# Second edge convolution: half of the gathered rows come from PE, and the source node is split as 3 blocks by 9 groups

## The chip, the cores and the metric

The kernel runs on one core of a Trainium2 chip. The metric is the device time of one execution in microseconds. The engines are named as in the profile: PE (TensorE; PEld is its weight load), DVE (VectorE), ACT (ScalarE), POOL (GpSimd) and SP (SyncE, which only issues DMAs here). Each has its own instruction queue; they meet through semaphores alone.

## The reference

Four graph layers over 3125 nodes and 100,000 edges with 16 features, the edges sorted by their `dst`, each layer followed by a layer norm:

```python
x = layernorm(x + mean of edge_attr_16 over dst)
x = layernorm(x + L1(x))         # two edge convolutions
x = layernorm(x + L2(x))         # edge network: rows x[src], summed over dst
x = layernorm(x + L3(x))         # two graph convolutions: rows h[src], summed over dst

# second edge convolution of L1
w = relu(edge_attr_48 @ w1 + b1) @ w2 + b2           # per edge
s = s0[dst]; v = v0[dst]                             # rows gathered by dst
msg = s @ wa + (v . sh1) @ wb                        # 16 values per edge
node1 = mean of msg over src                         # scattered by src
```

## The kernel before, in words

The edges are padded to 98 supertiles of 1024 edges: 8 tiles of 128, an edge to a partition. The nodes are padded to 25 blocks of 128. The program has six stages, each a loop over supertiles or pairs: the mean (0 to 190 us), the first edge convolution (to 1310), the second (hidden rows from 1339, scatters to 2390), the edge network, and two graph convolutions (from about 3000). The order on each engine is written out by hand; semaphores with counts join the engines.

**One edge convolution** (`for l in range(2)` on each engine; `l` is 0 or 1), per supertile `s`, with two buffers `b`:

- SP loads the edge features (`load_eat`) and the indices (`load_idx`). POOL issues one indirect DMA per tile (`gather_half`, L485), which brings 128 rows of the node table into `gb`.
- PE computes the hidden rows (`hidden`, L801) and per tile the edge weights into PSUM (`weights`, L811; two matmuls of each go together). ACT applies Relu to the hidden rows (L579).
- DVE multiplies weights and gathered rows, two tiles at a time (`products_of`, L1182: the four products of a supertile are called P0 to P3 below), and reduces them to messages (`reduce_half`, L1190). In the second convolution it first forms `v . sh1` from the gathered rows: `vprod` (L1241), then a reduction (L1244) on which P0 waits.
- The scatter by `src` is a matmul. The node number is split as block + 5 times group: 5 blocks of 128 by 5 groups. ACT makes the block's one-hot, 640 columns, for 7 of the 8 tiles (`source_onehots`, L586 and L589), DVE for the last (L1259). DVE spreads the messages over the groups (`spread_half`, `big`, L1222) by the group's one-hot `oh_h`. PE multiplies the two, 5 matmuls per tile (`scatter_tile`, L795), into PSUM sums that stand through the whole loop.

PE's `step(s)` goes through four pairs of tiles: weights of the pair, then the scatter of two tiles of an earlier supertile; behind the third pair stands the hidden matmul of `s + 1`. DVE's `step(s)` runs P0, the first spread of `s - 1`, P1, the one-hots, a reduction, P2, the second spread, P3, a reduction.

**Windows.** Since `dst` is sorted, a supertile touches only one or two node blocks. `window_table` packs first block, last block and a running count into one number per supertile; `load_window` (L303) reads it into registers, and a loop with register bounds runs over the blocks. In the two graph convolutions (`p` is 3 and 4) ACT (L675, L680) and DVE (L1476) make the one-hots of a block that way, each for some of the tiles, and PE sums over them (L929, L933); L923 is a small closing matmul. PE gathers half of the rows there from the whole table (`gather_tiles`, L917).

## Time and profile before

| | |
|---|---|
| median of 3 runs | 3982.18 us (3972.01 to 3988.82) |
| the profiled execution, own time | 3973.7 us |
| its span, first to last instruction | 3971.9 us |
| busy in the span | PE 87%, PEld 73%, DVE 83%, ACT 73%, POOL 71% |
| mean granted TensorE clock | 0.943 of full speed |
| indirect DMAs: L485, L475 | 1568, 1029 |

A busy share is a mean over stages with different limits, so it says little of one stage. Each row of the trace has a line of the kernel before, an engine, an operation, and the tile written and those read, without buffer numbers. Matmuls overlap: a merged row's duration runs past the start of the next. "<-" names what ended the idle time ahead of an instruction; "issue" is time in which the engine waited for nothing that the profile shows.

### The profile page before, as it was taken

How to read it: one execution, taken by the hardware profiler on the slowest of the kernel's cores; microseconds unless marked ns; L12 is line 12 of the kernel's file. 1: busy time of each engine (PE TensorE's matmuls, PEld its weight loads, DVE VectorE, ACT ScalarE, POOL GpSimd, SP SyncE). 2: the span in 40 equal slices, each digit the busy share in tenths (PEclk: the TensorE clock that was granted, in tenths of full speed). 3: DMA queues.
4: the chain of work that ended last, by engine and by line, in shares of the span. 5: the costliest groups of instructions: out<-in, count | busy, mean ns of one | idle time of the engine just before them, and what ended most of it. 6: DMA issues, size and time to landing. Idle time of an engine off the chain costs nothing.

```text
span 3971.9 us, 107442 instructions
## 1 busy us (share of the span) xinstructions
PE 3446.6 (87%) x29290; PEld 2897.5 (73%) x29291; DVE 3299.7 (83%) x6445; ACT 2902.0 (73%) x3881; POOL 2804.3 (71%) x2743
## 2 busy tenths in 40 slices
PE   3569999999999699999999996888886888878887
PEld 3448888888888477777777776888875777767775
DVE  6789999999999688888888887888876887777776
ACT  2149999999999599999999994555533666646665
POOL 6557777777777477777777765777734777667774
PEclk9989999999999799999999997887877999989999
DMA  6011111111111321111111111111102322222221
GB/s 82 28 16 26 24 24 24 24 24 24 24 24 24 22 31 29 31 29 31 29 31 31 30 31 26 35 36 30 31 18 30 45 43 42 37 38 43 43 42 29
DMA packets 284088, 125.43 MB, mean 32 GB/s; under 512 B 178942, under 2 KB 258770, under 8 KB 284054
## 3 DMA queue, kind: packets, MB, share of 16 engines
q1 hardware_dynamic: 186838, 89.52, 9.9%
q0 software_dynamic: 83104, 29.07, 9.2%
q10 hardware_dynamic: 14112, 6.43, 0.7%
q8 instruction: 16, 0.26, 0.0%
q14 instruction: 18, 0.15, 0.0%
HBM read 123.01 MB, written 1.78 MB: 31 GB/s over the span
## 4 chain that ended last, share of the span: by engine, by line
PE 36%; POOL 24%; issue 21%; DVE 11%; DVEq 4%; DMA 3%; POOLq 0%; ACT 0%; SPq 0%; ACTq 0%
POOL gb L485 17%; PE ps L795 10%; PE ps L811 10%; POOL gb L475 7%; PE ps L917 6%; PE ps L866 2%; PE ps L801 2%; PE ps L709 2%; PE ps L933 2%; DVE rest L1072 1%; DMA eat<-vtab 1%; DVE oht L1451 1%; DVE xt L1182 1%; DMA gb<-table,idx 1%; PE ps L929 1%
## 5 line engine op out<-in xcount | busy, mean ns | idle before, releaser
L485 POOL DMA_INDIRECT gb<-table,idx x1568 | 1619.0, 1033 | 555.5 <-issue 449.5
L475 POOL DMA_INDIRECT gb<-table,idx x1029 | 1068.5, 1038 | 500.7 <-issue 442.9
L795 PE MATMUL ps<-big,oh 128*128 128x290 f32 (+1 forms) x7840 | 1265.7, 309 | 1.7 <-DVE big L1222 1.7
L795 PEld LDWEIGHTS ps<-big,oh 128*128 128x128 f32 x7840 | 1072.3, 191 | 124.2 <-DVE big L1222 2.2
L811 PE MATMUL ps<-w,ht 128*128 128x320 f32 x3136 | 1008.0, 444 | 111.6 <-DVE xt L1182 109.9
L586 ACT ACTIVATE oh<-iota_f,src_n 128x640 fp32r<-128x640 f32 x1372 | 1024.6, 815 | 0.0
L589 ACT ACTIVATE oh<-oh,ones 128x2560 fp32r<-128x2560 f32 (+1 forms) x392 | 849.3, 2167 | 12.8
L811 PEld LDWEIGHTS ps<-w,ht 128*128 128x128 f32 x3136 | 557.3, 191 | 371.8 <-DVE xt L1182 179.4
L1182 DVE TENSOR_TENSOR xt<-ps,gb 128x640 f32<-128x640 f32 x784 | 643.5, 821 | 77.3 <-PE ps L811 25.4
L675 ACT ACTIVATE rest<-rest,dst_f x1220 | 383.0, 389 | 318.0 <-PE ps L933 265.2
L1190 DVE TENSOR_REDUCE msg<-xt 128x80 f32<-128x1280 f32 (+1 forms) x392 | 580.9, 1482 | 0.0
L917 PE MATMUL ps<-tabb,oht 128*128 128x240 bf16 x4410 | 513.2, 276 | 49.7 <-DVE mk L1465 30.2
L917 PEld LDWEIGHTS ps<-tabb,oht 128*128 128x128 bf16 x4410 | 430.4, 101 | 99.5 <-DVE mk L1465 35.9
L1222 DVE TENSOR_TENSOR big<-parts,oh_h 128x1160 fp32r<-128x1160 f32 (+1 forms) x392 | 426.7, 1089 | 0.2
L1451 DVE TENSOR_SCALAR oht<-eat,pid_c 128x640 bf16<-128x640 f16 (+1 forms) x980 | 314.1, 386 | 100.9 <-DMA eat<-vtab 93.3
L1465 DVE TENSOR_TENSOR mk<-ps,oh_h 128x480 bf16<-128x480 f32 (+1 forms) x490 | 274.0, 597 | 76.3 <-PE ps L917 75.5
L866 PE MATMUL ps<-tabb,oht 128*128 128x80 bf16 x6615 | 301.2, 220 | 20.0 <-ACT oht L630 14.7
L866 PEld LDWEIGHTS ps<-tabb,oht 128*128 128x128 bf16 x6615 | 295.2, 112 | 22.4 <-issue 15.6
L579 ACT ACTIVATE ht<-ps,b 113x512 f32<-113x512 f32 x196 | 134.6, 687 | 161.5 <-PE ps L801 161.5
L709 PE MATMUL ps<-v,oh 128*128 128x96 f32 x1168 | 183.7, 322 | 71.7 <-DVE oh L1056 50.3
L709 PEld LDWEIGHTS ps<-v,oh 128*128 128x128 f32 x1168 | 175.7, 238 | 79.3 <-issue 79.1
L680 ACT ACTIVATE rest<-rest,ones x244 | 202.1, 828 | 30.1
(228 smaller groups left out, 2924.1 us busy)
## 6 DMA issues: line engine op xcount, KB each, us to landing
gb<-table,idx POOLq DMA_INDIRECT x2597, 2.4
eat<-in_eat SPq DMA_DIRECT2D x196, 192.0 KB, 2.5
eat<-vtab SPq DMA_DIRECT2D x98, 160.0 KB
eat<-vtab SPq DMA_DIRECT2D x49, 288.0 KB
eat<-vtab SPq DMA_DIRECT2D x98, 128.0 KB
rest<-in_edge_attr ACTq DMA_DIRECT2D x98, 64.0 KB, 1.9
idx<-in_src SPq DMA_DIRECT2D x245, 4.0 KB
idx<-in_dst SPq DMA_DIRECT2D x196, 4.0 KB, 1.6
```

Of the source, the lines that this page charges most:

```text
L475: nc.gpsimd.indirect_dma_start(out=(gb if p == 2 else gr)[:, b, t, 0:tabw[p]], out_offset=None, in_=tabs[p], in_offset=bass.IndirectOffset ...
L485: nc.gpsimd.indirect_dma_start(out=gb[:, b, t, 0:tabw[p]], out_offset=None, in_=tabs[p], in_offset=bass.IndirectOffsetOnAxis(ap=idx[:, b, ...
L586: nc.scalar.activation(oh5[:, b, t, :], iota_f[:, 0:CW], ACT.Abs, bias=src_n[:, bass.ds(s, 1), t]).then_inc(a_abs[l], 1)
L589: nc.scalar.activation(oh5[:, b, t0:t1, :], oh5[:, b, t0:t1, :].bitcast(F32), ACT.Relu, bias=ones[:, 0:1], scale=-1.0).then_inc(a_done[l], 1)
L709: mm = nc.tensor.matmul(out, oh_r[:, h, t, :], rhs_of(h, t), start=False, stop=False, skip_group_check=True)
L795: mm = nc.tensor.matmul(out, oh5[:, b, t, c * P:(c + 1) * P], big[:, b, t, 0:W], start=False, stop=False, skip_group_check=True)
L811: mm = nc.tensor.matmul(ps[:, WPAIR[l][t // 2 % 2] + c, 0:MJ * D], ht[:, b, (t // 2) * P:(t // 2 + 1) * P], w2[l][:, c, :], start=True, st ...
L866: mm = nc.tensor.matmul(ps[:, bank, u * AW:(u + 1) * AW], oht[:, k, c, e:e + P], tabk[:, c, part, :, :], start=(c + part == 0), stop=(c == ...
L917: mm = nc.tensor.matmul(ps[:, 5 + g, (t % 2) * GW:(t % 2 + 1) * GW], oht[:, b, c, t * P:(t + 1) * P], tabc[:, c, :, :], start=(c == 0), st ...
L1182: V.tensor_tensor(pv, wv, repeat(xin, 2, J_), ALU.mult).then_inc(p_done[l], 1)
L1190: V.tensor_reduce(msg[:, b, 4 * h:4 * h + 4, 0:J_], pv, AX.X, ALU.add).then_inc(r_done[l], 1)
L1222: V.tensor_tensor(big[:, b, 4 * h:4 * h + 4, 0:NH * MP[l]].rearrange("p t (h f) -> p t h f", h=NH), repeat(parts[l][:, b, 4 * h:4 * h + 4, ...
```

## The change

Only tiles 0 to 3 of the second edge convolution's supertiles are still gathered by POOL. For tiles 4 to 7 PE forms the rows as one-hot times table, over the one or two node blocks of the supertile: SP loads the edges' `dst` as a row broadcast over the partitions (`dr`), DVE compares it with the node numbers of a block (`window_onehots`, 512 columns), PE multiplies with three bf16 parts of the table (`window_rows`, 12 matmuls of 28 columns per block, into PSUM bank 4), and ACT copies the rows into `gb` (`copy_rows`). DVE builds the table's parts once ahead of the loop.

The source node of that convolution is split as 3 blocks by 9 groups: the block's one-hot has 384 columns and ACT makes all 8; the spread has 4 x 288 columns instead of 4 x 160; PE scatters with 3 matmuls per tile of 288, 256 and 256 columns instead of 5 of 160.

Some semaphores are shared. In the last two convolutions ACT, not PE, waits for DVE's one-hots of a block, ahead of its Relu, and PE waits for DVE's selected rows before the second group of `gather_tiles` rather than ahead of the scatter.

```diff
 NC = 5
 NH = NB // NC
 CW = NC * P
-AT = 7
+NCL = [NC, 3]
+NHL = [NH, 9]
+AT = [7, T]
+SBANK = [[0, 1, 2, 3, 4], [0, 1]]
+G1 = [9, 8, 8]
+SUM1 = [(0, 0), (1, 0), (1, 8 * 2 * D)]
+LD = [2, 1]
+HALVES = [2, 1]
+WT = T // 2
+WR = 4
 WPAIR = [[6, 6], [2, 6]]
 EH = 64
...
+        ohg = rest[:, OG0:OG0 + WR * WT * P // 2].bitcast(BF16).rearrange("p (r n) -> p r n", r=WR)
+        TG0 = OG0 + WR * WT * P // 2
+        tabg = rest[:, TG0:TG0 + NB * 3 * MF // 2].bitcast(BF16).rearrange("p (q k f) -> p q k f", k=3, f=MF)
+        DR0 = 2 * T * CW - 3 * WT * P - REST
+        dr = rest[:, DR0:DR0 + WT * P].bitcast(F16).rearrange("p (b n) -> p b n", b=2)
...
+                if p == 0:
+                    sp.wait_ge(s_drowv, 1)
+                    sp.dma_start(dtab, drow_v).then_inc(s_vtab, 16)
                 if p == 1:
+                    sp.wait_ge(s_vtab, 16)
+                    sp.wait_ge(s_accd, 2)
+                    for b in range(2):
+                        load_drow(b, b)
...
-                        for h in range(2):
+                        for h in range(HALVES[p]):
                             sp.wait_ge(gl_in[p][b][h], i * 16 * (T // 2))
                         load_idx(p, b, i * 2 + b)
+                        if p == 1:
+                            sp.wait_ge(p_done[1], i * 8 + (4 * b - 7))
+                            load_drow(b, i * 2 + b)
...
-                        for h in range(2):
+                        for h in range(HALVES[p]):
                             pool.wait_ge(p_done[p], i * 8 + (4 * b + 2 * h - 6))
                             gather_half(p, b, i + 1, h)
...
-                    t0, t1 = 4 * h, min(4 * h + 4, AT)
+                    t0, t1 = 4 * h, min(4 * h + 4, AT[l])
+                    cw = NCL[l] * P
                     for t in range(t0, t1):
-                        nc.scalar.activation(oh5[:, b, t, :], iota_f[:, 0:CW], ACT.Abs,
-                                             bias=src_n[:, bass.ds(s, 1), t]).then_inc(a_abs[l], 1)
-                    act.wait_ge(a_abs[l], s * AT + t1)
-                    nc.scalar.activation(oh5[:, b, t0:t1, :], oh5[:, b, t0:t1, :].bitcast(F32),
+                        nc.scalar.activation(oh5_l[l][:, b, t, 0:cw], iota_f[:, 0:cw], ACT.Abs,
+                                             bias=src_nl[l][:, bass.ds(s, 1), t]).then_inc(a_abs[l], 1)
+                    act.wait_ge(a_abs[l], s * AT[l] + t1)
+                    nc.scalar.activation(oh5_l[l][:, b, t0:t1, 0:cw], oh5_l[l][:, b, t0:t1, 0:cw].bitcast(F32),
                                          ACT.Relu, bias=ones[:, 0:1], scale=-1.0).then_inc(a_done[l], 1)
...
                     source_onehots(s, b, 1)
+                    if l == 1:
+                        if first and b == 0:
+                            copy_rows(0, 0, True)
+                        if not last:
+                            copy_rows(s + 1, 1 - b, first and b == 0)
+
+                def copy_rows(s, b, first):
+                    act.wait_ge(ge_done, s + 1)
+                    if not first:
+                        act.wait_ge(p_done[1], s * 4 - 4)
+                    nc.scalar.activation(gb[:, b, T - WT:T, 0:MF],
+                                         ps[:, 4, 0:32 * WT].rearrange("p (t f) -> p t f", f=32)[:, :, 0:MF],
+                                         ACT.Copy).then_inc(gc_done, 1)
 
                 if l == 0:
-                    act.wait_ge(s_hfill, 1)
-                    act.wait_ge(s_srct, 1)
+                    act.wait_ge(s_prep, 2)
                 if l == 1:
                     act.wait_ge(w_mm[0], NSUP * 4)
...
+                        act.wait_ge(od_ready[p], off + c + 1)
...
-                W = NH * MP[l]
+                W = NHL[l] * MP[l]
                 if l == 0:
                     pe.wait_ge(s_node, 1)
-                for bk in range(5 if l == 0 else 2):
+                for bk in SBANK[l] if l == 0 else SBANK[l] + [4]:
...
+                    pe.wait_ge(s_thirds, 2)
+                    pe.sem_inc(gc_done, 1)
+                    pe.sem_inc(og_used, BIAS + WR)
...
                         pe.wait_ge(l_done[l], s * 2 + 2)
-                    for c in range(NC):
-                        out = ps[:, c, 0:W] if l == 0 else ps[:, c // 3, (c % 3) * W:(c % 3 + 1) * W]
-                        mm = nc.tensor.matmul(out, oh5[:, b, t, c * P:(c + 1) * P], big[:, b, t, 0:W],
+                    for c in range(NCL[l]):
+                        bank, at, w = (c, 0, W) if l == 0 else SUM1[c] + (G1[c] * MP[1],)
+                        mm = nc.tensor.matmul(ps[:, bank, at:at + w], oh5_l[l][:, b, t, c * P:(c + 1) * P], big[:, b, t, 0:w],
                                               start=False, stop=False, skip_group_check=True)
                     mm.then_inc(sc_mm[l], 1)
 
...
                     if t % 2 == 1:
                         mm.then_inc(w_mm[l], 1)
+
+                def window_rows(s, b):
+                    pe.wait_ge(gc_done, s + 1)
+                    nc.tensor.matmul(ps[:, 4, 0:32 * WT], zeros[:, 0:P], zeros[:, 0:32 * WT], start=True, stop=False,
+                                     skip_group_check=True)
+                    lo, hi, off = load_window(pe, s)
+                    with pe.Fori(lo, hi) as c:
+                        c = nc.s_assert_within(c, 0, NB - 1, skip_runtime_bounds_check_because="a block index out of the window table")
+                        turn = pe.snap((off + c) & (WR - 1), min_val=0, max_val=WR - 1)
+                        pe.wait_ge(og_ready, off + c + 1)
+                        for t in range(WT):
+                            oh = ohg[:, bass.ds(turn, 1), t * P:(t + 1) * P].rearrange("p o n -> p (o n)")
+                            for part in range(3):
+                                mm = nc.tensor.matmul(ps[:, 4, 32 * t:32 * t + MF], oh,
+                                                      tabg[:, bass.ds(c, 1), part, :].rearrange("p o f -> p (o f)"),
+                                                      start=False, stop=False, skip_group_check=True)
+                        mm.then_inc(og_used, 1)
+                    nc.tensor.matmul(ps[:, 4, 480:512], zeros[:, 0:P], zeros[:, 0:32], start=False, stop=False,
+                                     skip_group_check=True).then_inc(ge_done, 1)
 
                 def step(s, b, n, first, last):
                     for g in range(T // 2):
...
+                        if l == 1 and g == 2 and not last:
+                            window_rows(s + 1, 1 - b)
 
                 hidden(0, 0, 1)
                 for b in range(2):
...
-                        pe.wait_ge(mk_done[p], s * 3 + (g + 1))
+                        if g < 2:
+                            pe.wait_ge(mk_done[p], s * 3 + (1, 3)[g])
...
-                    pe.wait_ge(mk_done[p], s * 3 + 6)
+                    if not ahead:
+                        pe.wait_ge(mk_done[p], s * 3 + 6)
...
                         pe.wait_ge(of_ready[p], off + c + 1)
-                        pe.wait_ge(od_ready[p], off + c + 1)
...
-                    V.tensor_tensor(big[:, b, 4 * h:4 * h + 4, 0:NH * MP[l]].rearrange("p t (h f) -> p t h f", h=NH),
-                                    repeat(parts[l][:, b, 4 * h:4 * h + 4, :].bitcast(F32), 2, NH),
-                                    bc(oh_h[:, b, 4 * h:4 * h + 4, :], MP[l]), ALU.mult).then_inc(o_done[l], 1)
...
+                    V.tensor_tensor(big[:, b, 4 * h:4 * h + 4, 0:NHL[l] * MP[l]].rearrange("p t (h f) -> p t h f", h=NHL[l]),
+                                    repeat(parts[l][:, b, 4 * h:4 * h + 4, :].bitcast(F32), 2, NHL[l]),
+                                    bc(oh_l[l][:, b, 4 * h:4 * h + 4, :], MP[l]), ALU.mult).then_inc(o_done[l], 1)
+
+                def window_onehots(s, b, n):
+                    dve.wait_ge(dr_in[b], n * 16)
+                    lo, hi, off = load_window(dve, s)
+                    with dve.Fori(lo, hi) as c:
+                        c = nc.s_assert_within(c, 0, NB - 1, skip_runtime_bounds_check_because="a block index out of the window table")
+                        turn = dve.snap((off + c) & (WR - 1), min_val=0, max_val=WR - 1)
+                        dve.wait_ge(og_used, off + c + 1)
+                        V.tensor_scalar(ohg[:, bass.ds(turn, 1), :].rearrange("p o n -> p (o n)"), dr[:, b, :],
+                                        node_g[:, bass.ds(c, 1)], None, ALU.is_equal).then_inc(og_ready, 1)
+
...
                     elif l == 1:
-                        dve.wait_ge(gl_in[p][b][1], n * 16 * (T // 2))
+                        dve.wait_ge(gc_done, s + 2)
...
                     products_of(s, b, 0, first)
+                    if l == 1 and not last:
+                        window_onehots(s + 1, 1 - b, n + b)
...
-                    if not first:
-                        dve.wait_ge(sc_mm[l], s * T)
-                    V.tensor_scalar(oh5[:, b, AT, :], iota_f[:, 0:CW], src_v[:, bass.ds(s, 1), AT], None,
-                                    ALU.is_equal).then_inc(l_done[l], 1)
+                    if AT[l] < T:
+                        if not first:
+                            dve.wait_ge(sc_mm[l], s * T)
+                        V.tensor_scalar(oh5[:, b, AT[l], :], iota_f[:, 0:CW], src_v[:, bass.ds(s, 1), AT[l]], None,
+                                        ALU.is_equal).then_inc(l_done[l], 1)
...
+                    link(V.tensor_scalar(src_h1[:, :, :], src_h1[:, :, :], ROUND, -ROUND, ALU.add, ALU.add))
+                    V.scalar_tensor_tensor(out=src_n1[:, :, :], in0=src_h1[:, :, :], scalar=float(cw1),
+                                           in1=src_f[:, :, :], op0=ALU.mult, op1=ALU.subtract).then_inc(s_thirds, 1)
+                    low = t2[:, :, 0:MF]
+                    link(V.tensor_copy(tabg[:, :, 0, :], tab[:, :, 0:MF]))
+                    link(V.tensor_tensor(low, tab[:, :, 0:MF], tabg[:, :, 0, :], ALU.subtract))
+                    link(V.tensor_copy(tabg[:, :, 1, :], low))
+                    link(V.tensor_tensor(low, low, tabg[:, :, 1, :], ALU.subtract))
+                    link(V.tensor_copy(tabg[:, :, 2, :], low))
+                    window_table(blk, win, NSUP)
+                    dve.sem_inc(s_thirds, 1)
                     link(V.tensor_scalar(rcs[:, :], rcs[:, :], float(MJ) ** -0.5, None, ALU.mult))
                     dve.wait_ge(s_row, 16)
                     link(V.tensor_copy(row_f, row_i))
```

On DVE, in the second convolution's loop: before, from the wait for the weights to the first spread of the step (`xt` is the product, `parts` the split messages).

```order
L1177 REGISTER_ALU [waits w_mm1]
L1182 TENSOR_TENSOR xt<-ps,gb 128x640 [waits r_done1]
L1208 CAST parts<-msg 128x4x16 [waits o_done1,r_done1]
L1221 REGISTER_ALU [waits m_lo1,l_done1]
L1222 TENSOR_TENSOR big<-parts,oh_h 128x4x160 [waits sc_mm1]
```

And now, from the same product on (`rest` holds the window's one-hot and the broadcast row; ISA rows and ALU rows are the sequencer's).

```order
L1282 TENSOR_TENSOR xt<-ps,gb 128x640 [waits r_done1]
L343 ISA [waits dr_in1]
L343 TENSOR_LOAD win
L343 ISA x2
L1329 REGISTER_ALU
L1329 UNCONDITIONAL_BRANCH
L1329 ISA
L1333 REGISTER_ALU [waits og_used]
L1333 ISA
L1333 TENSOR_SCALAR rest<-rest,node_g 128x512
```

Between P0 and the cast there now stand a register load, a loop entry and the one-hot of each block; the loop's branch, the cast and the spread follow.

On PE, the same loop, behind the scatter of the third pair: before, the hidden matmul and the weights of the fourth pair.

```order
L800 ISA [waits h_act1]
L801 MATMUL ps<-eat,w_1 128x512 [waits eat_in1_1]
L809 REGISTER_ALU
L811 MATMUL ps<-w_1,ht 128x320 [waits p_done1]
L811 MATMUL ps<-w_1,ht 128x320
L795 MATMUL ps<-big,oh 128x160 x10
```

And now, from the same wait on; 12 matmuls of 28 columns, the loop's branch and a closing matmul follow, and only then the weights of the fourth pair.

```order
L873 ISA [waits h_act1]
L874 MATMUL ps<-eat,w_1 128x512 [waits eat_in1]
L890 REGISTER_ALU
L891 MATMUL ps<-zeros 128x128 [waits gc_done]
L343 ISA
L343 TENSOR_LOAD win
L343 ISA x2
L894 REGISTER_ALU
L894 UNCONDITIONAL_BRANCH
L894 ISA
L901 ISA [waits og_ready]
L901 REGISTER_ALU
```

The window's matmuls now stand between the hidden rows and the weights on which DVE's last product of the step waits.

## Rows read from the trace of the kernel before

**Rows 1.** One stretch: its us, busy of PE, PEld, DVE, ACT, POOL; PEclk
```profile
1450.00:2350.00 900.00, 850.02 (x4998) 686.64 (x4996) 764.92 (x1379) 865.77 (x863) 690.03 (x690) 1.00 0.16 30
```

**Rows 2.** Groups of instructions, 1450 to 2430 us (busy, mean | idle before)
```profile
L485 POOL DMA_INDIRECT gb<-table,idx x708 | 708.7, 1001 | 215.8 <-issue 215.8
```

**Rows 3.** DVE in order of time, one period and more (start, duration)
```profile
1901.84 0.82 DVE L1182 TENSOR_TENSOR xt<-ps,gb 128x640 f32<-128x640 f32 x1
...
1906.98 0.32 DVE L1241 TENSOR_TENSOR vprod<-gb,rhat 128x96 f32<-128x96 f32 x1 [1.20 <-DMA gb<-table,idx]
...
1907.81 0.83 DVE L1182 TENSOR_TENSOR xt<-ps,gb 128x640 f32<-128x640 f32 x1 [0.23 <-DVE gb L1244]
...
1908.65 0.82 DVE L1222 TENSOR_TENSOR big<-parts,oh_h 128x640 fp32r<-128x640 f32 x1
...
1910.36 0.55 DVE L1259 TENSOR_SCALAR oh<-iota_f,src_v 128x640 fp32r<-128x640 f32 x1
1910.83 1.48 DVE L1190 TENSOR_REDUCE msg<-xt 128x64 f32<-128x1280 f32 x1
1912.22 0.82 DVE L1182 TENSOR_TENSOR xt<-ps,gb 128x640 f32<-128x640 f32 x1
```

**Rows 4.** Groups of instructions, first edge convolution, 300 to 1280 us
```profile
L1222 DVE TENSOR_TENSOR big<-parts,oh_h 128x1160 fp32r<-128x1160 f32 x179 | 243.2, 1359 | 0.0
```

**Rows 5.** Lines L303 and L1067 on DVE, 102.3 to 104.2 us (ns; starts)
```profile
L303 DVEq TENSOR_LOAD <-win x1: 311/311/311, 102.6 to 102.6; - x1
...
L1067 DVE TENSOR_SCALAR rest<-dst_f,rest x1: 569/569/569, 104.0 to 104.0; 128x16 f16 x1
```

**Rows 6.** DVE in order of time, first of the last two convolutions
```profile
3401.30 0.56 DVE L1476 TENSOR_TENSOR rest<-dst_f,rest  x1 [0.21 <-issue]
3402.51 0.56 DVE L1476 TENSOR_TENSOR rest<-dst_f,rest  x1 [0.65 <-issue]
3403.02 0.18 DVE L1445 TENSOR_TENSOR oh_h<-src_h,iota_f 128x20 f32<-128x20 f32 x1
3403.13 1.43 DVE L1451 TENSOR_SCALAR oht<-eat,pid_c 128x512 bf16<-128x512 f16 x5
```

**Rows 7.** The page's costliest groups
```profile
L680 ACT ACTIVATE rest<-rest,ones x244 | 202.1, 828 | 30.1
```

**Rows 8.** PE in order of time, first edge convolution
```profile
800.63 1.75 PE L795 MATMUL ps<-big,oh 128*128 128x290 f32 x10
802.22 1.24 PE L811 MATMUL ps<-w,ht 128*128 128x320 f32 x4
```

**Rows 9.** PE in order of time, second edge convolution
```profile
1909.63 1.48 PE L795 MATMUL ps<-big,oh 128*128 128x160 f32 x10
1910.95 1.06 PE L801 MATMUL ps<-eat,w 128*128 128x512 f32 x2
1911.85 1.24 PE L811 MATMUL ps<-w,ht 128*128 128x320 f32 x4
1912.68 1.04 PE L795 MATMUL ps<-big,oh 128*128 128x160 f32 x6
```

**Rows 10.** PE in order of time, first of the last two convolutions
```profile
3266.08 2.73 PE L917 MATMUL ps<-tabb,oht 128*128 128x240 bf16 x25
...
3274.89 0.47 PE L929 MATMUL ps<-gb,rest 128*128 128x48 bf16 x3 [0.97 <-issue]
...
3276.41 4.40 PE L917 MATMUL ps<-tabb,oht 128*128 128x240 bf16 x25
```

**Rows 11.** Groups of instructions on ACT, 1450 to 2430 us
```profile
L586 ACT ACTIVATE oh<-iota_f,src_n 128x640 fp32r<-128x640 f32 x626 | 467.5, 815 | 0.0
...
L589 ACT ACTIVATE oh<-oh,ones 128x2560 fp32r<-128x2560 f32 x90 | 219.0, 2433 | 2.9
```

**Rows 12.** DVE in order of time, start of the second edge convolution
```profile
1356.24 0.21 DVE L1231 TENSOR_TENSOR vprod<-gb,rhat 128x48 f32<-128x48 f32 x1 [10.63 <-DMA gb<-table,idx]
```

**Rows 13.** Line L1476, who waited for it (us, times)
```profile
  PE ps L929: 18.9, 19
```

113 lines of the change are left out of this document (81 added, 32 removed).

## The prediction

> **What bounds the kernel now.** I read the table of stretches first, then the groups of instructions of one stretch, then the engines in order of time inside it. The change works in the second edge convolution. In its middle, 1450 to 2350 us [rows 1], ACT, PE and DVE are busy 96, 94 and 85 per cent and the granted clock is 1.00, so a busy share names no bound. The groups do: POOL issues one gather after another, 708 of them, and its own time and the issue time ahead of each make (708.7 + 215.8) / 708 = 1.306 us per gather [rows 2]. Eight per supertile are 10.45 us. That is the period, as DVE shows in order of time [rows 3]: the product (L1182) that starts at 1901.84 comes again at 1912.22, 10.38 us later. In each period DVE stands 1.20 us at `vprod`, released by the gather's DMA. Nothing else on DVE stands still except 0.23 us behind its own reduction. So POOL bounds this stage, and DVE has 10.38 - 1.20 = 9.18 us of its own work in it. The question is what is second, and what the change does to the second.
>
> **Removed.** Four of the eight gathers: POOL falls to 4 x 1.306 = 5.2 us per supertile and is no longer near the bound. DVE's wait of 1.20 us goes if the rows of tiles 4 to 7 come in time. DVE also loses the one-hot of tile 7 (L1259): 1910.36 to 1910.83, 0.47 us [rows 3].
>
> **Added on DVE, where I expect the end of the period.**
> - The spread (`big`, twice per supertile) grows from 640 to 1152 columns. The first convolution has it at 1160 columns: 1.36 us [rows 4], against 0.82 us [rows 3]. 2 x 0.53 = +1.06 us (0.53 for the eight columns less).
> - The group one-hot has 72 columns for 40: an estimate of +0.03 us.
> - The window one-hot stands between the first product P0 and the spread. Before, P0 at 1907.81 is followed by the spread at 1908.65, 0.84 us [rows 3]. Now the sequencer, which has only just been let past the wait for DVE's reduction, issues P0 and then a register load, register arithmetic and a loop entry, and only then the one-hot. The trace has such a sequence in the first stage: load at 102.6, the loop's first instruction at 104.0 [rows 5], 1.4 us, with a wait of its own inside. Where the load was issued earlier, the loop entry left a gap of 0.21 us behind the instruction ahead of it [rows 6]. So the one-hot starts 0.83 + 0.21 = 1.04 us (load hidden) to 1.45 us after P0. I take 1.45, since the rows of the order put the load directly behind P0. From the loop's last instruction to the next instruction behind the loop took 0.51 us (3402.51 to 3403.02), and the one-hot of 512 columns 1.43 / 5 = 0.29 us [rows 6], so it fits inside that 0.51. With an estimate of 0.1 for the small cast the spread starts 1.45 + 0.5 + 0.1 = 2.05 us after P0: +1.21 us.
>
> A supertile in one node block: 9.18 - 0.47 + 1.06 + 0.03 + 1.21 = 11.01 us of DVE, against 10.38. That is +0.63 us, over 97 periods **+61 us**.
>
> **Supertiles in two blocks.** L680 ran 244 times in two convolutions [rows 7], so 122 windows for 98 supertiles: 24 have two. The second pass costs DVE 3402.51 - 3401.30 = 1.21 us [rows 6]. PE has to follow it: spread end at 2.05 + 1.36 = 3.4 us after P0, six scatters of 256 to 288 columns (ten of 290 take 1.59 us [rows 8], so 0.95), the hidden matmul 0.90 (1910.95 to 1911.85), the window's matmuls, then two weight matmuls 0.83 (1911.85 to 1912.68) [rows 9], on which P3 waits. A pass of 18 matmuls with register addresses and its closing matmul took 1.52 us (3274.89 to 3276.41) [rows 10]; for 12 and the zero fill I take 1.3. So P3 could start at 7.4; DVE itself gets there at 2.05 + 1.27 (spread without its overlapped end) + 4.4 (an estimate: two products 1.5, the small ones 0.25, reduction 1.39 (1910.83 to 1912.22) and spread 1.27) = 7.7. PE is 0.3 us ahead. A second pass on PE has a gap of 0.97 us before it [rows 10] and 0.8 of matmuls: 1.7 to 1.8, which is 1.4 to 1.5 past that margin. So 1.21 + 1.4 = 2.6 us each, 24 x 2.6 = **+62 us**. Bounds: 24 x 0.3, if both loops hide, to 24 x 3.0.
>
> **Hidden, and what it costs without its cover.** PE's scatter falls from 40 matmuls of 160 columns to 24 of 256 to 288: 40 x 0.132 = 5.3 us [rows 9] against 24 x 0.155 = 3.7 [rows 8]. That 1.6 us buys nothing here, as PE is not the end; its window rows use it up. ACT drops too: an instruction of 640 columns took 0.815 us and one of 2560 2.433 [rows 11], so 384 and 1536 columns are estimated at 0.60 and 1.57. Its copy of the gathered rows comes last in its step. The round is: copy, DVE's `vprod` and reduction 0.83, 3.4 to the spread's end, 0.95 and 0.95 on PE, then ACT's hidden rows, four one-hots, one Relu and the copy, 0.6 + 2.1 + 1.6 + 0.3. Together 10.7 us: hidden under 11.0, by 0.3 only. The one-hot's source row is a broadcast load on SP's queue, queued behind the wait for P0 two steps back, a whole period ahead of its use.
>
> **Before and behind the loop.** The set-up gets about a dozen more DVE instructions ahead of step 0; there DVE sits idle 10.63 us until the first gathers land [rows 12], so I price it at nothing; were that cover gone, it could cost as much as those 10 us. One more bank part to empty: +1 us.
>
> **The last two convolutions.** PE no longer waits for DVE's block one-hots; ACT does, ahead of its Relu (828 ns mean [rows 7]), and PE waits for that Relu. ACT used to run ahead and loses that. Bounds: nothing, as now the DVE is seldom last, to 244 x 0.83 = 200 us if DVE is always last. PE waited for that DVE line only 19 times [rows 13]; 19 x 0.83 = 16 us, less the wait saved on PE's own queue: I take **+8 us**.
>
> **Sum.** 61 + 62 + 1 + 8 = +132 us. The profiled execution took 3973.7 us by its own time, 0.2 per cent under the median of 3982.18; 3973.7 + 132 = 4106, and against the median 4114. I forecast **4110 us**, slower by 3.2 per cent.
>
> **A rule of the skill.** The register load took 311 ns here [rows 5]. The Trainium skill, DMA: Bandwidth & Descriptors, section "Latency and other measured facts", gives a tensor_load a floor of about 600 ns; by that the gap behind P0 would grow by 0.3 us, an estimate of +28 us over 97 periods, and the sum would be 4135. The row decides.
>
> **Rivals.**
> 1. *The sequencer's work is hidden* (the other side). If load and loops lie wholly behind P0, as the 0.51 us behind the loop lies behind an instruction of 0.56 [rows 6], a step is 9.18 - 0.47 + 1.06 + 0.03 + 0.29 = 10.09 us, and a second block adds 0.29: 97 x -0.29 + 24 x 0.29 = -21 us, 3953 us. It decides if the gap between P0 and the one-hot stays below about 0.2 us. Against it: the 1.4 us of that sequence [rows 5] are more than P0's 0.83 [rows 3]. Half hidden (load hidden, second passes on DVE alone): 97 x 0.22 + 24 x 1.21 = +50, 4024 us.
> 2. *PE loses its clock.* PE will stand 1.4 us between its weights and the spread's end, and then run short matmuls. In the last convolutions a gap of 0.97 us among short matmuls was followed by 25 matmuls in 4.40 us, where the same 25 had taken 2.73 ten microseconds earlier [rows 10]: most of that time was at the 1.2 GHz level. A loss like that, 1.7 us, in each period adds 165 us, 4270; in half of them 4190. For it: this row. Against it: long f32 matmuls still fill most of the period, and the clock held at 1.00 with PE's present waits [rows 1]. The Trainium skill, TensorE: Matmul & The Clock Gate, section "What's actually happening", says that the clock follows how busy PE has recently been; the rows agree.
> 3. *ACT's late Relu binds the last two convolutions*: half of the 244 windows pay 0.83 us, +100 us, about 4205.
>
> **How the numbers follow.** The forecast's case (4050 to 4165: the bounds of the two loop terms) 0.60; clock 0.15; late Relu 0.05; half hidden 0.11; wholly hidden 0.06, spread about 3953; the rest beyond. Leaving out a tenth on each side, the range is 4010 to 4230. A difference of 0.5 per cent, 20 us, is about what a measurement of this kernel can tell from none. Faster by more: 0.06, from the first rival; within it 0.08; slower 0.86.
>
> **What would show it.** Right: POOL idle for nearly half of the stage; a period near 11.0 us in the early supertiles (first block, one window each) and some 2.6 us more where two blocks meet; DVE with no DMA wait, but idle some 0.6 us between P0 and the window's one-hot, released by nothing ("issue"); PE waiting for the spread. Wrong: a period below 10.4 in the early part, DVE waiting for ACT's copy each time, a granted clock under 0.95 in this stage, or the last two convolutions longer by over 20 us.

## The result and the profile after

The change makes the kernel slower: 4103.1 us, median of 4 runs (4095.89 to 4107.38), against 3985.5 us for the kernel before beside it (4 runs, 3972.01 to 3992.32). The ratio is 1.0302, 95% interval 1.0285 to 1.0319. The forecast was 4110 us, the range 4010 to 4230.

The profiled execution spans 4104.5 us, against 3971.9. Lengths of the stages, worked out as differences of the start times of DVE rows:

| stage | before, us | after, us |
|---|---|---|
| first edge convolution, first product to last spread | 1075.1 | 1081.3 |
| from there to the first `vprod` reduction of the second one's loop | 65.1 | 63.6 |
| that loop, 95 periods | 991.9 | 1111.8 |
| edge network, first product to last block one-hot | 543.7 | 562.2 |
| the two graph convolutions, from DVE's third group of gather one-hots (L1451 before) to the sums | 452.5 + 454.0 | 449.6 + 448.0 |

The change sits in the loop: +119.9 us. The edge network's +18.5 is no part of it: its code is the same in all 14 profiles of this study, and it took from 543.7 to 562.2 us in them (556.6 and 559.8 in two kernels that differ from the one before in the edge convolutions alone). The difference of the medians, 117.6 us, is the one to explain, not the 132.6 of the two spans.

First the stretch that answers to [rows 1], in the same columns:

```profile
1450.00:2350.00 900.00, 774.58 (x4549) 571.53 (x4548) 778.80 (x1256) 623.29 (x930) 303.60 (x311) 0.96 0.14 34
```

No engine is near 900 any more: PE 86 per cent, DVE 87, ACT 69, POOL 34. So the period is made of waits, and the waits of the same stretch (engine, line, releaser; us, times, longest) say which:

```profile
POOL gb L539 <- DVE xt L1282: 518.9, 77, 9.1
ACT ht L633 <- PE ps L874: 256.7, 77, 5.2
...
PE ps L868 <- DVE big L1322: 104.5, 74, 2.2
...
DVE rest L1333 <- issue: 56.7, 95, 0.7
...
DVE xt L1282 <- PE ps L884: 38.1, 21, 2.8
```

POOL and ACT wait for others. DVE waits for no DMA; it waits 95 times some 0.6 us for nothing that the profile shows, ahead of the window's one-hot (L1333), and 21 times for PE's weights ahead of a product. PE waits for the spread in nearly every period (74 times). Both sides of that are seen in order of time. DVE, one period of a supertile with one block (answers to [rows 3]):

```profile
1805.82 0.82 DVE L1282 TENSOR_TENSOR xt<-ps,gb 128x640 f32<-128x640 f32 x1 [0.21 <-DVE gb L1358]
1807.31 0.35 DVE L1333 TENSOR_SCALAR rest<-rest,node_g 128x512 f16 x1 [0.67 <-issue]
1807.68 0.20 DVE L1308 CAST parts<-msg 128x64 fp32r<-128x64 f32 x1
1807.88 1.36 DVE L1322 TENSOR_TENSOR big<-parts,oh_g 128x1152 fp32r<-128x1152 f32 x1
...
1816.77 0.82 DVE L1282 TENSOR_TENSOR xt<-ps,gb 128x640 f32<-128x640 f32 x1 [0.23 <-DVE gb L1358]
```

The spread starts 2.06 us after P0 (forecast 2.05), and P0 comes again after 10.95 us (forecast 11.01). The period before that one belongs to a supertile in two blocks; DVE first, then PE:

```profile
1793.66 0.35 DVE L1333 TENSOR_SCALAR rest<-rest,node_g 128x512 f16 x1 [0.57 <-issue]
1794.53 0.35 DVE L1333 TENSOR_SCALAR rest<-rest,node_g 128x512 f16 x1 [0.51 <-issue]
...
1795.26 1.36 DVE L1322 TENSOR_TENSOR big<-parts,oh_g 128x1152 fp32r<-128x1152 f32 x1
...
1802.67 0.82 DVE L1282 TENSOR_TENSOR xt<-ps,gb 128x640 f32<-128x640 f32 x1 [1.65 <-PE ps L884]
```

```profile
1796.67 1.16 PE L868 MATMUL ps<-big,oh 128*128 128x288 f32 x6 [2.15 <-DVE big L1322]
1797.63 1.91 PE L874 MATMUL ps<-eat,w 128*128 128x512 f32 x2
...
1799.44 0.52 PE L901 MATMUL ps<-rest 128*128 x12
1800.16 0.86 PE L901 MATMUL ps<-rest 128*128 x12 [0.19 <-issue]
...
1801.30 1.34 PE L884 MATMUL ps<-w,ht 128*128 128x320 f32 x4
```

DVE pays 0.87 us for the second one-hot. PE, which has stood 2.15 us for the spread, then runs the hidden matmul in 1.91 us where it takes 1.02 in the one-block periods, then its two window passes, and only then the weights; DVE's last product waits 1.65 us for them.

The half speed of the hidden matmul is not what makes DVE wait. In another two-block step PE stands as long and the clock stays whole; PE, then DVE:

```profile
2030.23 1.01 PE L868 MATMUL ps<-big,oh 128*128 128x288 f32 x6 [2.15 <-DVE big L1322]
2031.08 1.02 PE L874 MATMUL ps<-eat,w 128*128 128x512 f32 x2
...
2033.71 0.87 PE L901 MATMUL ps<-rest 128*128 x12 [0.84 <-issue]
```

```profile
2036.23 0.82 DVE L1282 TENSOR_TENSOR xt<-ps,gb 128x640 f32<-128x640 f32 x1 [1.65 <-PE ps L884]
```

DVE waits the same 1.65 us: PE now stands 0.84 us ahead of its second window pass instead. Where the granted clock is low for longer, the weights run slow too and the step grows. A longer step, the one without loss and the first one, in the columns of the stretch above (the clock is 0.77, 1.00 and 0.87):

```profile
1665.20:1679.85 14.65, 11.89 (x68) 8.48 (x67) 10.38 (x18) 8.87 (x14) 4.88 (x6) 0.77 0.12 29
2025.40:2038.95 13.55, 10.41 (x70) 7.75 (x69) 10.38 (x18) 9.27 (x15) 3.86 (x4) 1.00 0.12 30
1791.80:1805.36 13.56, 11.05 (x70) 7.92 (x69) 10.39 (x18) 8.73 (x14) 3.86 (x4) 0.87 0.13 30
```

Of the 24 two-block steps six keep the whole clock and take 13.45 to 13.55 us, 13.5 in the mean; the slowest takes 14.73. Over the loop, 71 periods of one block take 10.95 us in the mean and 24 of two blocks 13.93 (sums of the differences of the `vprod` reductions' starts); before, all 95 take 10.44.

### The profile page after: what moved, and what is told of

Read it like the earlier page. It is cut to its first block, busy times and chain, and to the rows that moved or that the text cites. A ratio compares the mean times of both kernels' runs of the same rounds, so it can differ in the third digit from the quotient of the medians.

```text
span 4104.5 us, 110377 instructions
## 1 busy us (share of the span) xinstructions
PE 3456.7 (84%) x29383; PEld 2849.5 (69%) x29384; DVE 3423.0 (83%) x6481; ACT 2707.0 (66%) x4077; POOL 2428.7 (59%) x2351
## 4 chain that ended last, share of the span: by engine, by line
PE 43%; issue 18%; DVE 16%; DVEq 6%; POOL 6%; ACT 5%; DMA 3%; ACTq 1%; SPq 0%; POOLq 0%
PE ps L868 13%; PE ps L884 13%; POOL gb L529 6%; PE ps L874 4%; PE ps L1014 3%; DVE big L1322 3%; PE ps L962 3%; PE ps L779 2%; DVEq L343 2%; ACT oh L641 2%; PE ps L901 2%; DVE xt L1282 1%; DMA eat<-vtab 1%; DMA gb<-table,idx 1%; DVE rest L1169 1%
## 5 line engine op out<-in xcount | busy, mean ns | idle before, releaser
L539 POOL DMA_INDIRECT gb<-table,idx x1176 | 1223.3, 1040 | 1065.8 <-DVE xt L1282 708.4
L529 POOL DMA_INDIRECT gb<-table,idx x1029 | 1088.5, 1058 | 499.2 <-issue 455.5
L868 PE MATMUL ps<-big,oh 128*128 128x290 f32 (+1 forms) x6272 | 1131.0, 323 | 132.9 <-DVE big L1322 132.8
L868 PEld LDWEIGHTS ps<-big,oh 128*128 128x128 f32 x6272 | 920.4, 192 | 293.0 <-DVE big L1322 182.8
L641 ACT ACTIVATE oh<-iota_f,src_n 128x384 fp32r<-128x384 f32 (+1 forms) x1470 | 928.5, 702 | 21.7 <-PE ps L868 21.7
L644 ACT ACTIVATE oh<-oh,ones 128x1536 fp32r<-128x1536 f32 (+2 forms) x392 | 733.7, 1872 | 12.8
L1014 PEld LDWEIGHTS ps<-tabb,oht 128*128 128x128 bf16 x4410 | 433.7, 102 | 101.5 <-DVE mk L1602 36.2
L962 PEld LDWEIGHTS ps<-tabb,oht 128*128 128x128 bf16 x6615 | 300.3, 113 | 33.5 <-DVE mk L1541 17.8
L1322 DVE TENSOR_TENSOR big<-parts,oh_g 128x1152 fp32r<-128x1152 f32 x196 | 265.4, 1354 | 1.7
L1322 DVE TENSOR_TENSOR big<-parts,oh_h 128x1160 fp32r<-128x1160 f32 x196 | 266.5, 1360 | 0.1
```

The lines of the kernel that those rows point to most:

```text
L529: nc.gpsimd.indirect_dma_start(out=(gb if p == 2 else gr)[:, b, t, 0:tabw[p]], out_offset=None, in_=tabs[p], in_offset=bass.IndirectOffset ...
L539: nc.gpsimd.indirect_dma_start(out=gb[:, b, t, 0:tabw[p]], out_offset=None, in_=tabs[p], in_offset=bass.IndirectOffsetOnAxis(ap=idx[:, b, ...
L641: nc.scalar.activation(oh5_l[l][:, b, t, 0:cw], iota_f[:, 0:cw], ACT.Abs, bias=src_nl[l][:, bass.ds(s, 1), t]).then_inc(a_abs[l], 1)
L644: nc.scalar.activation(oh5_l[l][:, b, t0:t1, 0:cw], oh5_l[l][:, b, t0:t1, 0:cw].bitcast(F32), ACT.Relu, bias=ones[:, 0:1], scale=-1.0).the ...
L868: mm = nc.tensor.matmul(ps[:, bank, at:at + w], oh5_l[l][:, b, t, c * P:(c + 1) * P], big[:, b, t, 0:w], start=False, stop=False, skip_gro ...
L962: mm = nc.tensor.matmul(ps[:, bank, u * AW:(u + 1) * AW], oht[:, k, c, e:e + P], tabk[:, c, part, :, :], start=(c + part == 0), stop=(c == ...
```

## The experiments

Ratios are against the kernel before, beside which each group of runs was timed, with 95% intervals. The changed kernel itself is at 1.0302. "Loop" is the 95 periods as above.

| run | median, us | ratio | loop, us |
|---|---|---|---|
| E1 load moved | 4035.2 | 1.0128 (1.0108 to 1.0148) | 1047.7 |
| E2 one-hots moved | 4049.3 | 1.0166 (1.0148 to 1.0185) | 1062.1 |
| E3 window matmuls first | 4126.1 | 1.0374 (1.0345 to 1.0403) | 1141.5 |
| E4 split alone | 4037.0 | 1.0131 (1.0110 to 1.0152) | 1053.6 |
| E5 weights first | 4066.8 | 1.0210 (1.0185 to 1.0235) | 1077.9 |
| E6 = E1 + E5 | 3994.9 | 1.0027 (1.0013 to 1.0042) | 1005.3 |
| E7 split alone, spread in two pieces | 4027.4 | 1.0109 (1.0090 to 1.0127) | 1043.3 |
| E8 last two convolutions as before | 4112.9 | 1.0316 (1.0299 to 1.0333) | 1112.2 |
| E9 kernel before, pieces apart | 3942.9 | 0.9908 (0.9892 to 0.9925) | 950.6 |
| E10 split alone, pieces apart | 3998.9 | 1.0059 (1.0039 to 1.0079) | 1013.6 |
| E11 = E6, pieces apart | 3988.6 | 1.0027 (1.0015 to 1.0039) | 1005.3 |
| E12 = E9 in both edge convolutions | 4025.1 | 1.0117 (1.0096 to 1.0139) | 950.7 |

### E1: the register load at the start of DVE's step

```diff
+                    if l == 1 and not last:
+                        bounds = load_window(dve, s + 1)
                     dve.wait_ge(gl_in[p][b][0], n * 16 * (T // 2))
...
-                        window_onehots(s + 1, 1 - b, n + b)
+                        window_onehots(s + 1, 1 - b, n + b, bounds)
```

> Only the register load of the window's bounds moves on DVE, from behind the product P0 to the start of the step; loop, one-hot and everything else stay. If the load stands in the gap between P0 and the one-hot (the prediction's sum), the one-hot starts about 1.05 us after P0 and not 1.45, the one-block period falls from 10.95 to about 10.55, and the time by 95 x 0.4 = 38 us, to about 4065. If the loop's entry alone fills the gap, or PE or ACT end the period, nothing changes: 4103 within 10 us.

Measured: 68 us less than the changed kernel by the medians, not 38. DVE in order of time:

```profile
1811.25 0.82 DVE L1282 TENSOR_TENSOR xt<-ps,gb 128x640 f32<-128x640 f32 x1 [0.23 <-DVE gb L1360]
1811.99 0.34 DVE L1333 TENSOR_SCALAR rest<-rest,node_g 128x512 f16 x1
...
1812.62 1.36 DVE L1322 TENSOR_TENSOR big<-parts,oh_g 128x1152 fp32r<-128x1152 f32 x1
```

The one-hot starts 0.74 us after P0, right behind it, and the spread after 1.37. The gap is gone whole, though the loop's entry still stands there. So the gap belonged to the load and its arithmetic; the entry alone fits behind P0. One-block periods go to 10.24. Two-block ones stay 3.1 us longer (13.35).

### E2: the one-hots at the start of the step

```diff
+                    if l == 1 and not last:
+                        window_onehots(s + 1, 1 - b, n + b)
                     dve.wait_ge(gl_in[p][b][0], n * 16 * (T // 2))
...
                     products_of(s, b, 0, first)
-                    if l == 1 and not last:
-                        window_onehots(s + 1, 1 - b, n + b)
```

> DVE makes the window's one-hots at the start of the step, behind the long reduction of the step before, and not between P0 and the spread. If DVE's step with its gap sets the period, P0 is followed by the spread after 0.85 us and not 2.06, the one-hot's 0.35 us is paid elsewhere, and the one-block period falls to about 10.05; two-block steps lose as much and the second entry, and keep PE's late weights, about 11.9. Sum 71 x 0.9 + 24 x 2.0 = 112 us less, about 3990. If PE's or ACT's round of the step (copy, hidden rows, scatters) sets the period, it stays at 10.7 or more and the time above 4060. If the loop only moves its idle time to the new place, the time stays near 4100.

Measured: between the cases. P0 to spread is 0.84 us as expected, but one-block periods alternate between 10.2 and 10.75: every other step stands 0.4 us ahead of the one-hot and 0.24 ahead of `vprod`, both "issue". Two steps make one turn of DVE's loop, so these read as the steps at its back edge, where the load comes too late for its cover (not tried). So a part of the idle time moved along, and the place right behind an early load (E1) is the better one.

### E3: PE's window matmuls ahead of the scatters

```diff
                         weights(s, b, 2 * g + 1, first)
+                        if l == 1 and g == 2 and not last and not (first and b == 0):
+                            window_rows(s + 1, 1 - b)
                         for t in (2 * g, 2 * g + 1):
```

The call behind the hidden matmul goes (but for the first step).

> Only PE's order changes: the window's matmuls of the next supertile stand ahead of the first two scatters of the half step, where PE waits for the spread, and not behind the hidden rows. If the two-block steps are long because PE's second pass makes the weights of P3 late, the 1.65 us that DVE waits there goes, these steps fall from 13.93 to about 11.85, one-block steps stay at 10.95, and the time falls by 24 x 2.1 = 50 us, to about 4053. If the second pass is long on DVE alone, nothing changes (4103). If the matmuls now delay the scatters and so the hidden rows, one-block steps grow by some tenths and the time goes above 4120.

Measured: slower, by 23 us. The two-block periods did not fall (14.19), and 13 one-block periods rose to 12.4 and more. PE in one of these, then what DVE waits for:

```profile
1405.20 0.87 PE L901 MATMUL ps<-rest 128*128 x12 [0.27 <-issue]
1406.34 0.20 PE L905 MATMUL ps<-zeros 128*128 128x32 bf16 x1 [0.28 <-issue]
1406.58 1.67 PE L868 MATMUL ps<-big,oh 128*128 128x288 f32 x6
1408.05 1.80 PE L874 MATMUL ps<-eat,w 128*128 128x512 f32 x2
```

```profile
1414.49 0.26 DVE L1357 TENSOR_TENSOR vprod<-gb,rhat 128x96 f32<-128x96 f32 x1 [1.05 <-ACT gb L668]
```

PE's idle time ahead of the spread isn't free room for the window pass: the pass has idle time of its own around its loop, and behind it scatters and hidden matmul ran at about half speed (1.67 and 1.80 us for 0.98 and 1.02; the granted clock from 1406.5 to 1410 us was 0.56). The hidden rows come late, so ACT's one-hots, so its copy of the gathered rows, and DVE's `vprod` waits 1.05 us. That is the copy round which the prediction found hidden by 0.3 us.

### E4: the split alone

The 3 by 9 split with all eight rows gathered by POOL: `HALVES` is `[2, 2]`, and window rows, their one-hots and the copy are left out.

> The 3 by 9 split of the source node alone: all eight rows per supertile are gathered by POOL as before, no window rows, no one-hots of them, no copy. If POOL's eight gathers hide DVE's longer spread (about 9.8 us of DVE work against 10.44), the period stays at 10.44 and the time is that of the kernel before, less what the last two convolutions gained: 3970 to 3990. If the longer spread costs by itself wherever it stands, 95 x 0.6 = 57 us more: about 4040.

Measured: 1.0131, a period of 11.05 us. So the split costs over 50 us even where DVE has time for it. DVE still waits for the gathers (101 us in 82 periods of 1500 to 2400 us), so POOL is the bound, and POOL has become slower. Rows of POOL and of DVE at the same place:

```profile
1906.35 0.94 POOL L535 DMA_INDIRECT gb<-table,idx  x1 [0.30 <-issue]
1907.59 1.60 POOL L535 DMA_INDIRECT gb<-table,idx  x1 [0.30 <-issue]
1909.50 0.94 POOL L535 DMA_INDIRECT gb<-table,idx  x1 [0.30 <-issue]
```

```profile
1907.03 1.35 DVE L1309 TENSOR_TENSOR big<-parts,oh_g 128x1152 fp32r<-128x1152 f32 x1
1908.64 0.82 DVE L1269 TENSOR_TENSOR xt<-ps,gb 128x640 f32<-128x640 f32 x1 [0.26 <-PE ps L875]
```

The second gather starts while the spread runs (1907.03 to 1908.38) and ends 0.81 us after the spread's end. In 1450 to 2350 us, 163 gathers started inside a spread; each of them ended 0.81 to 0.83 us after that spread. The other 486, whatever else DVE was doing, took at most 0.99. Before, the spread of 0.82 us did the same with 123 gathers (up to 1.31 us each), and so did the one-hot of tile 7 (L1259) with 86. One of these, POOL and DVE of the kernel before:

```profile
1460.46 1.14 POOL L485 DMA_INDIRECT gb<-table,idx  x1 [0.30 <-issue]
```

```profile
1460.23 0.55 DVE L1259 TENSOR_SCALAR oh<-iota_f,src_v 128x640 fp32r<-128x640 f32 x1
```

The one-hot ends at 1460.78, the gather 0.82 us later. Measured against a free gather of 0.944 us (the median), the spread's holds made 31.9 us in these 900 us before, the one-hot's 7.2. The Trainium skill, SBUF — State Buffer, section "Who interferes with whom", says that a DVE instruction with two SBUF inputs contends with a GpSimd instruction that reads SBUF, because its second input comes through a read interface that the two share, and that such contention is an exclusive lock; the rows of the spread agree. E7, E9 and E10 test it.

### E5: weights ahead of the window's matmuls

```diff
                         weights(s, b, 2 * g + 1, first)
+                        if l == 1 and g == 3 and not last:
+                            window_rows(s + 1, 1 - b)
                         for t in (2 * g, 2 * g + 1):
...
-                        if l == 1 and g == 2 and not last:
-                            window_rows(s + 1, 1 - b)
```

> Only PE's order changes: the window's matmuls of the next supertile stand behind the last two weight matmuls of the step, not ahead of them. If the two-block steps are long because PE's second pass holds back the weights for which DVE's last product waits, that wait (1.65 to 2.8 us) goes, these steps fall from 13.93 to about 11.85 (DVE's own second one-hot stays), one-block steps stay at 10.95, and the time falls by 24 x 2.1 = 50 us, from 4103 to about 4053. If PE as a whole is the bound in these steps, the wait only turns up later, at the next product or the spread, and the time stays within 10 us of 4103.

Measured: 36 us less. P3's long wait goes (DVE's waits for these weights fall from 38.1 us, up to 2.8 each, to 23.1, up to 1.7). Against 10.91 for one block a second block now costs (1077.9 - 95 x 10.91) / 24 = 1.7 us instead of 3.0. Eight two-block steps take 11.74 to 11.82, which is DVE's second one-hot alone (0.87); in the other 16 the granted clock falls early in the step, and they take 12.0 to 13.1.

### E6: both repairs

> Both repairs together: the register load at the start of DVE's step, and PE's window matmuls behind the last weight matmuls. If the two terms are separate, one-block steps take 10.22 us as with the load alone, two-block steps 10.22 + 0.87 = 11.1, the loop of 95 periods 992 us, the same as in the kernel before, and the time about 3980 (from 4035 with the load alone). If PE binds once DVE's gap is gone (its own work of a two-block step is near 11.6 us), the two-block steps stay above 12 and the time near 4010.

Measured: 3994.9, level with the kernel before but for 0.27 per cent. One-block periods are 10.2, and a second block costs (1005.3 - 95 x 10.2) / 24 = 1.5 us. Most two-block periods are 11.05 as expected; eight periods take 12.0 to 12.3. PE around the start of one of those (at 1769.64):

```profile
1762.70 1.01 PE L868 MATMUL ps<-big,oh 128*128 128x288 f32 x6 [1.44 <-DVE big L1322]
...
1766.77 0.91 PE L901 MATMUL ps<-rest 128*128 x12 [0.78 <-issue]
...
1768.69 2.33 PE L884 MATMUL ps<-w,ht 128*128 128x320 f32 x4
1770.36 1.91 PE L868 MATMUL ps<-big,oh 128*128 128x288 f32 x6
```

Behind the two gaps the four weight matmuls take 2.33 us for 1.24 and the scatters 1.91 for 1.14: that is the second rival's mechanism, the loss of the clock, at a few places. The same two gaps stand in 16 other two-block steps of this loop, and the clock holds there.

### E7, E9 and E10: does the spread hold POOL?

E7 halves the instruction, back to back:

```diff
-                    V.tensor_tensor(big[:, b, 4 * h:4 * h + 4, 0:NHL[l] * MP[l]].rearrange("p t (h f) -> p t h f", h=NHL[l]),
+                    for t in range(4 * h, 4 * h + 4, 2):
+                        ins = V.tensor_tensor(big[:, b, t:t + 2, 0:NHL[l] * MP[l]].rearrange("p t (h f) -> p t h f", h=NHL[l]),
...
```

> The 3 by 9 split alone, with the wide spread issued as two instructions of two tiles each in place of one of four. In the run with the split alone each gather that started while a spread ran ended 0.82 us after that spread, whatever its start. If the spread keeps POOL out until the instruction ends, the hold is halved: the two stretched gathers per supertile shorten by about 0.3 us each and the period falls from 11.05 to about 10.5, the time by some 50 us to about 3990. If the stretch comes from the spread's traffic as a whole, or from PE (its clock falls behind the waits there), halving the instruction changes nothing: 4037 within 10 us.

Measured: the loop has two rhythms. 20 periods, most of them early, take 10.2 us, the other 75 take 11.2. POOL and DVE in the slower one:

```profile
1915.01 1.67 POOL L535 DMA_INDIRECT gb<-table,idx  x1 [0.30 <-issue]
```

```profile
1914.44 1.42 DVE L1311 TENSOR_TENSOR big<-parts,oh_g 128x576 fp32r<-128x576 f32 x2
1915.78 0.82 DVE L1269 TENSOR_TENSOR xt<-ps,gb 128x640 f32<-128x640 f32 x1
```

This gather starts in the first piece and ends 0.82 us after the second; so do 68 of the 80 that start in a first piece from 1450 to 2350 us, and the other 12 end 0.82 us after the first. So back to back the pieces mostly hold as one. The same instructions give 10.2 or 11.2 us, by where the gathers fall: they are stretched by 0.28 us in a period of the quick rhythm and by 1.19 in one of the slow, in the mean. What was expected, that half an instruction holds half as long, was wrong.

E9 and E10 put a product, which reads weights from PSUM, between the pieces (and let PE's scatters wait for two tiles):

```diff
                         split_half(s - 1, 1 - b, 1, first)
-                        spread_half(s - 1, 1 - b, 0, first)
+                        spread_half(s - 1, 1 - b, 0, first, 0)
                     products_of(s, b, 1, first)
+                    spread_half(s - 1, 1 - b, 0, first, 1)
```

> The 3 by 9 split alone (eight gathers), with the wide spread in two pieces that stand a product apart and not back to back. In the run with the pieces back to back, a gather that started in one piece was held on into the next, and the period went over from 10.1 to 11.15 as soon as gathers began to fall into spreads. If the unbroken stretch of the spread is what holds POOL, each hold is now at most 0.75 us, the period falls from 11.05 to between 10.2 and 10.6, and the time to 3960 to 3995. If more gathers are hit by shorter holds, the sum stays: 4037 within 15 us.

Measured: 10.67 us in the mean, a little over the 10.6 expected, and 38 us less than E4 by the medians. The hold is at most one piece; from 1450 to 2350 us 244 gathers start inside one, and they take 1.09 us in the median.

> The kernel before, with its spread of the second edge convolution (four tiles) issued as two instructions of two tiles with a product, which reads from PSUM, between them; scatters wait for two tiles in place of four. If the spread holds back every gather that starts while it runs, the hold is at most 0.45 us in place of 0.82, the one stretched gather per supertile (1.30 us against 0.94) shortens, and the period falls from 10.40 to 10.1 or 10.2: 20 to 30 us less, about 3960. If POOL's pace has nothing to do with the spread, the period stays and the time is 3985 within 8 us; the two added instructions are hidden, as DVE waits 1.2 us per period for the gather.

Measured: 3942.9 us, ratio 0.9908, the fastest kernel here, faster than both. POOL's gathers in 1450 to 2350 us, of E9:

```profile
L485 POOL DMA_INDIRECT gb<-table,idx x705 | 666.8, 946 | 214.9 <-issue 188.7 <-DVE xt L1185 26.2
```

against 1001 ns each before [rows 2]. No gather is stretched (at most 0.97 us): with pieces of 0.48 us the gathers settle beside them, and the 103 of 704 that still start inside one do so in its last 0.12 us. They settle beside the one-hot of tile 7 too: 73 start within 0.05 us of its start and are not held (at most 0.95 us). That fits a gain larger than expected, where only the spread's hold was counted. The period is 10.01, eight bare gathers of (666.8 + 214.9) / 705 = 1.25 us. The first edge convolution, untouched here, has 179 gathers of up to 1.59 us as ever. So DVE's hold on POOL is shown, and it was a part of the bound before the change.

### E8: the last two convolutions as before

```diff
-                        act.wait_ge(od_ready[p], off + c + 1)
                         act.sem_inc(s_turn, 1)
...
                         pe.wait_ge(of_ready[p], off + c + 1)
+                        pe.wait_ge(od_ready[p], off + c + 1)
```

PE's waits for each of DVE's products come back too.

> The change without its part in the last two convolutions: PE waits for DVE's block one-hots and for each of its products again, and ACT no longer waits ahead of its Relu. The prediction had this part at +8 us; by it the time falls from 4103 to about 4095. The two traces show these stages 452.5 and 454.0 us before, 449.6 and 448.0 after; if that difference is this part's doing, the time rises by about 9 us, to 4112, and the stages go back to some 453. If it is chance from run to run, neither moves by more than 3 us.

Measured: 4112.9, ten more, though the intervals of the two ratios overlap; by the stages 453.0 and 450.8. The four kernels with the old waits have 903.7 to 906.7 us for the two stages together, the ten with the new ones 893.6 to 901.2. So this part gains 9 us in the mean, where the prediction had a loss of 8.

### E11 and E12: where pieces apart buy nothing

> The whole change with both repairs (early load, weights ahead of the window's matmuls) and the spread in two pieces a product apart. POOL is far from the bound here, so shorter holds buy nothing; DVE has two more instructions, an estimate of 0.06 us each, 11 us in all. PE can start its scatters 0.65 us sooner: if the 8 steps of 12.0 to 12.3 us come from PE's gap ahead of the spread and the half clock behind it, they go to 11.1, 9 us less. Sum: 3995 within 8 us. If PE's wait for the spread ends most steps, the time falls by 20 us or more, to 3975.

Measured: as expected, the loop is 1005.3 again and the ratio 1.0027. One-block periods are 10.32 for 10.2, and a second block costs (1005.3 - 95 x 10.32) / 24 = 1.0 us for 1.5: this reads as PE's sooner start paying for what the two instructions cost.

> As the run on the kernel before with the spread in two pieces a product apart, now in the first edge convolution too, where the spread has 1160 columns and 179 gathers of 537 in 980 us were stretched to 1.42 us. If POOL's gathers set the pace there as they did in the second one, its period of 10.9 us falls by up to 0.7 us, 98 times, and the time from 3943 to between 3880 and 3920. If PE sets it (964.7 us busy of 980, no wait of its own over 0.6 us), the shorter holds buy nothing and the two added DVE instructions cost nothing: 3943 within 10 us.

Measured: 4025.1, 82 us above E9; both cases missed. In the first edge convolution the gathers are freed (954 ns in the mean for 1062) but POOL now waits for DVE, and DVE for PE, 300 to 1280 us:

```profile
POOL gb L485 <- DVE xt L1183: 179.4, 151, 1.6
...
PEld ps L812 <- DVE xt L1183: 148.0, 166, 1.3
...
DVE xt L1183 <- PE ps L812: 107.7, 167, 0.7
```

There PE had been busy 964.7 us of 980. The rows read so: a product for whose weights PE isn't ready now stands ahead of the second piece, DVE stands 0.65 us at P1 and at P3, and what it does too late PE then waits for. The stage grew from 1077.2 us in E9 to 1159.2.

## Why the prediction came out, step by step

- **What bounds it before**: POOL's gathers; right, and E9's 10.01 us shows it again. What the step did not see is inside its own figure: the 1.306 us of [rows 2] are 1.25 us of POOL and a share of gathers that the spread and the one-hot of tile 7 hold back.
- **DVE's step of 11.01 us**: right in size (10.95) and place (P0 to spread 2.06 for 2.05). The loop brings +48 us, not +61: the step is 0.06 us shorter than forecast, the mean before is 10.44 where the 10.38 of [rows 3] is one good period, and the loop has 95 periods for 97. The split of the 1.45 us into load and loop entry was wrong: the prediction kept 1.04 us with the load hidden; E1 has 0.74, no gap at all. Both lie in the sequencer, and without the load, its wait for the word and the arithmetic, the entry is done while P0 runs.
- **Two blocks, 24 times**: 3.0 us each instead of 2.6, +71 for +62. Where the clock stays whole it is 13.52 - 10.95 = 2.6, as forecast, but out of two misses that cancel: DVE's second pass is cheaper, 0.87 us for 1.21, and PE's lateness dearer, 1.65 for 1.4. The mis-sized term is PE's, 2.1 us in the mean of the 24: it left out that behind the long wait the clock is lost in 18 of them, and where the loss reaches the weights DVE waits up to 2.8 us. E5 and E6 show that PE's order makes most of this term.
- **POOL and ACT hidden**: right. POOL waits 518.9 of 900 us for DVE; DVE does not wait for ACT's copy in the stretch shown. How thin that cover is shows in E3.
- **Set-up at nothing**: right; of the 10.63 us of cover [rows 12] 3.93 are left, and the way to the loop is 1.5 us shorter.
- **The last two convolutions, +8**: this step failed, in sign. ACT did lose its lead (in 3170 to 3610 us it waits 68.6 us, 69 times, for DVE's one-hots, and PE 31.9 us, 35 times, for its Relu), but the stages are 9 us shorter, and E8 takes that back. The step priced what PE now waits for and not what it no longer waits for. Which of the removed waits pays was not tried.
- **Rivals**: *sequencer's work hidden* did not happen, but E1, a single moved load, makes most of it true. *PE loses its clock* happens at the two-block steps alone, 18 of the 24: the granted clock is 0.96 in the stretch for 1.00 in [rows 1]. *ACT's late Relu* did not bind. The register load took 314 ns on DVE in the median, near the 311 of [rows 5]. The Trainium skill, DMA: Bandwidth & Descriptors, section "Latency and other measured facts", gives such a load a floor of about 600 ns; the trace does not agree.

Not in the sum at all: the spread holds POOL, and the wide one for longer. It costs nothing in the changed kernel, whose POOL has time, but it is why half of the change, the split, is a loss of 1.3 per cent by itself (E4). Sum by the rows: 48 + 71 in the loop, -9 in the last two stages, -1.5 ahead of the loop, and +6 in the first edge convolution, 115 of the 117.6 us. The instructions of that last part are unchanged, yet all eleven profiles with the changed set-up have 1079 to 1082 us there, the two without it (E12 aside) 1075 and 1077. The rows show where it goes: from 300 to 1280 us the gathers that start inside a spread are stretched by 81.0 us in all, against 76.3 before. Why they fall differently stays open.

That the forecast came so near has luck in it: the sum was 132 us, and its terms are off by -13 (the step), +9 (two blocks) and -17 us (the last two convolutions), with +6 that no term had.

## What to carry to other kernels

Price a register load with its loop by what stands ahead of it in the engine's queue: 0.7 us per period behind P0 (0.82 us), nothing at the start of the step (E1). Where POOL's gathers set the pace, a DVE instruction like the spread or the one-hot of tile 7 is paid a second time by the gathers that it holds; here it helped to set the spread's pieces apart by a product, which reads PSUM, but only in the loop where PE wasn't the bound (the same edit gave -0.9 per cent in one loop and +2.1 in the other). And a forecast can land on the time with a term of the wrong sign: grade the terms by stages, not the sum.
